# A one-hot's product with the token number, made by ScalarE instead of VectorE

## The diff under test

DVE now writes the plain one-hot of the low digit into a buffer of its own, `low`. ACT multiplies it by the token's number (a scale for each partition) into the first half of `hot_lo`; DVE multiplies it by the tile's number into the second half and makes the one-hot of the high digit as before. PE waits for both. DVE rewrites `low` for the next piece after both products of the last one. ACT's products come in one run ahead of the first group's list, and then one after the second of an expert's four pairs of Gelus and one after the fourth pair. The zeros for a store to HBM come from a constant that was there already.

```diff
+        low = sb("onehot_low_plain", [P, HOT, PW], BF16)
-        zeros = sb("tap_zeros", [P, 2, P])
...
             def compact(g, piece):
                 pe.wait_ge(hot_ready, PIECES * g + piece + 1)
+                pe.wait_ge(token_ready, PIECES * g + piece + 1)
...
+            def token_products(g, piece):
+                s = piece % 2
+                if PIECES * g + piece >= 2:
+                    act.wait_ge(compacted, PIECES * g + piece - 1)
+                act.wait_ge(low_ready, PIECES * g + piece + 1)
+                act.activation(hot_lo[:, s, :, 0, :], low[:, :, :], ACT.Copy, scale=token_no[:, 0:1]).then_inc(token_ready, 1)
...
                 by_token(g)
+            for piece in range(PIECES):
+                token_products(0, piece)
             send_index(0)
...
                     m.then_inc(h_ready, 1)
+                    if n == 1 and e // EG + 1 < NGROUP and e % EG < 4:
+                        token_products(e // EG + 1, 2 * (e % EG))
                 search_step(e, 3 * (e % EG) + 2)
+                if e // EG + 1 < NGROUP and e % EG < 4:
+                    token_products(e // EG + 1, 2 * (e % EG) + 1)
...
-                low = hot_lo[:, s, :, 1, :]
+                by_tile = hot_lo[:, s, :, 1, :]
                 if part == 0:
...
                     if n >= 2:
                         dve.wait_ge(compacted, n - 1)
+                    if n:
+                        dve.wait_ge(hot_ready, n)
+                        dve.wait_ge(token_ready, n)
                     dve.wait_ge(step.sem, step.n)
+                    dve.tensor_tensor(low[:, :, :].rearrange("p n (r e) -> p n r e", e=EG),
+                                      view(lo[:, tiles, :], [EG, HOT], [0, RADIX], [1, EG]), numbers, ALU.is_equal).then_inc(low_ready, 1)
+                elif part == 1:
                     dve.tensor_tensor(hot_hi[:, s].rearrange("p n (r e) -> p n r e", e=EG),
                                       view(hi[:, tiles, :], [EG, HOT], [0, RADIX], [1, EG]), numbers, ALU.is_equal)
-                elif part == 1:
-                    dve.tensor_tensor(low.rearrange("p n (r e) -> p n r e", e=EG),
-                                      view(lo[:, tiles, :], [EG, HOT], [0, RADIX], [1, EG]), numbers, ALU.is_equal).then_inc(step.sem, 1)
-                    step.up()
-                elif part == 2:
-                    dve.wait_ge(step.sem, step.n)
-                    dve.tensor_scalar(hot_lo[:, s, :, 0, :], low, token_no[:, 0:1], None, ALU.mult).then_inc(step.sem, 1)
-                    step.up()
                 else:
-                    dve.wait_ge(step.sem, step.n)
-                    dve.tensor_tensor(low.rearrange("p n (r e) -> p n r e", e=EG), low.rearrange("p n (r e) -> p n r e", e=EG),
+                    dve.wait_ge(low_ready, PIECES * g + piece + 1)
+                    dve.tensor_tensor(by_tile.rearrange("p n (r e) -> p n r e", e=EG), low[:, :, :].rearrange("p n (r e) -> p n r e", e=EG),
                                       view(tile_no[:, tiles, :], [EG, HOT], [0, RADIX], [1, EG]), ALU.mult).then_inc(hot_ready, 1)
```

More of the change, by code:

```diff
@@ L1156, in experts @@
         pool_made, b1_turned, b1_ready = sem("expert_masks"), sem("b1_turned"), sem("b1_ready")
+        low_ready, token_ready = sem("low_ready"), sem("token_ready")
         hot_ready, compacted, masked_ready, index_ready = (sem(n) for n in ("hot_ready", "compacted", "masked_ready", "index_ready"))
@@ L1243, in pool_program @@
             pool.iota(back[:, :], [[1, 1]], base=P - 1, channel_multiplier=-1, allow_small_or_imprecise_dtypes=True)
-            pool.iota(odd[:, :], [[1, 1]], base=P - 1, channel_multiplier=-1)
-            pool.memset(zeros[:, :, :], 0.0).then_inc(step.sem, 1)
+            pool.iota(odd[:, :], [[1, 1]], base=P - 1, channel_multiplier=-1).then_inc(step.sem, 1)
             pool.wait_ge(step.sem, step.up())
@@ L1324, in sp_program @@
             sp.dma_start(b2n, b2.rearrange("e s k -> e (s k)")).then_inc(ld_b2, 16)
-            sp.dma_start(kernel_dram.rearrange("(k p) n -> p k n", p=P)[:, :, P:2 * P], zeros[:, :, :]).then_inc(st_zeros, 16)
+            sp.dma_start(kernel_dram.rearrange("(k p) n -> p k n", p=P)[:, :, P:2 * P], c.zero[:, :].rearrange("p (k n) -> p k n", k=2)).then_inc(st_zeros, 16)
             def weights(e):
@@ L1784, in dve_program @@
             for piece in range(PIECES):
-                for part in range(4):
+                for part in range(3):
                     onehots(0, piece, part)
@@ L1807, in dve_program @@
                     onehots(*hot, 2)
-                    onehots(*hot, 3)
                 search_step(e, n + 2)
@@ L1820, in dve_program @@
                     onehots(hot[0], hot[1] + 1, 2)
-                    onehots(hot[0], hot[1] + 1, 3)
         pool_program()
```

## The computation

```python
cap = int(1.5 * T / E)                      # T = 8192 tokens, E = 48: 256 slots per expert
logits = xf @ Wr.T
vals, idx = jax.lax.top_k(logits.T, cap)    # each expert picks its 256 tokens
w = softmax(vals)
xg = xf[idx]
h = gelu(einsum('ecd,esdm->ecsm', xg, W1) + b1)
y = einsum('ecsm,esmk->ecsk', h, W2) + b2
out = zeros_like(xf).at[idx].add(y * w)
```

## The kernel as it stood

| what | value |
|---|---|
| median of 3 runs | 2122.38 us (2109.41 to 2125.07) |
| profiled execution, its own time | 2112.81 us |
| profiled execution, span | 2110.3 us |
| PE busy | 1750.0 us, 83% |
| DVE busy | 1415.6 us, 67% |
| ACT busy | 824.5 us, 39% |
| POOL busy | 828.7 us, 39% |

### Profiler output for the unedited kernel

The page is one execution under the profiler, slowest core; times in us unless marked ns, Lnnn a source line. Parts: engine busy times, 40 slices in busy tenths (PEclk is TensorE's granted clock), DMA queues, the critical chain, the costliest instruction groups (busy, mean ns, idle before and its releaser), DMA issues. The chain is left out here.

```text
span 2110.3 us, 31083 instructions
## 1 busy us (share of the span) xinstructions
PE 1750.0 (83%) x11293; PEld 1334.0 (63%) x11293; DVE 1415.6 (67%) x3357; ACT 824.5 (39%) x1525; POOL 828.7 (39%) x871
## 2 busy tenths in 40 slices
PE   7888998899979996983348999999999730997998
PEld 4456776577657774761236777777887500885776
DVE  4556896689677876673877797978631148447774
ACT  2222443244324431341613444444466344115553
POOL 1210443135422552255011545444588566003544
PEclk8869998899989997895558999999999965998999
DMA  4010111101110111012421656565667560551111
GB/s 143 20 35 8 31 52 45 50 11 63 43 62 11 35 50 42 5 63 74 122 46 52 169 149 170 146 166 138 184 172 184 106 194 9 165 148 36 41 51 60
DMA packets 237635, 176.66 MB, mean 84 GB/s; under 512 B 81213, under 2 KB 231717, under 8 KB 237357
## 3 DMA queue, kind: packets, MB, share of 16 engines
q1 hardware_dynamic: 208968, 145.00, 23.4%
q0 software_dynamic: 18432, 27.54, 6.2%
q10 hardware_dynamic: 10084, 2.15, 0.5%
HBM read 133.39 MB, written 41.26 MB: 83 GB/s over the span
## 5 line engine op out<-in xcount | busy, mean ns | idle before, releaser
L1402 PE MATMUL ps<-late,w 128*128 128x256 f32 x1536 | 363.4, 387 | 2.9 <-ACT late L1561 2.9
L1402 PEld LDWEIGHTS ps<-late,w 128*128 128x128 f32 x1536 | 286.6, 193 | 40.6 <-ACT late L1561 5.3
L1298 POOL DMA_INDIRECT acc<-late,token_index x96 | 164.0, 1709 | 246.2 <-DVE late L1726 224.1
L1561 ACT ACTIVATE late<-ps,b_columns 128x256 f32<-128x256 f32 x384 | 158.8, 471 | 144.9 <-PE ps L1402 144.7
L579 POOL TENSOR_TENSOR numerators<-numerators,eps_kv_sum 128x272 f32<-128x272 f32 x64 | 48.7, 762 | 419.4 <-DVE numerators L1011 418.9
L1289 POOL DMA_INDIRECT gathered<-hrow,token_index x96 | 99.3, 1034 | 129.7 <-DMA token_index<-idx_dram 101.0
L949 DVE TENSOR_REDUCE key_max<-ps 128x8 f32<-128x512 f32 x128 | 82.4, 683 | 91.8 <-PE ps L700 91.5
L1726 DVE TENSOR_SCALAR late<-ps,gathered,inverse_sums 128x256 f32<-128x256 f32 x96 | 47.6, 538 | 129.3 <-PE ps L1426 124.6
L766 PEld LDWEIGHTS ps<-kv_blocks,query_featuresT 128*128 128x128 f32 x1024 | 124.8, 199 | 1.2 <-issue 1.0
L766 PE MATMUL ps<-kv_blocks,query_featuresT 128*128 128x34 f32 x1024 | 125.1, 279 | 0.0
L861 ACT ACTIVATE query_featuresT<-ps 128x512 f32<-128x512 f32 x128 | 75.5, 590 | 82.1 <-PE ps L756 82.1
(11 more groups left out here) (334 smaller groups left out, 4155.8 us busy)
## 6 DMA issues: line engine op xcount, KB each, us to landing
w<-in_L_ffn_W_dram SPq DMA_DIRECT2D x48, 1024.0 KB, 6.2
toeplitz_reversed<-kernel_dram SPq DMA_DIRECT2D x32, 512.0 KB, 4.0
w<-in_L_ffn_W_dram SPq DMA_DIRECT2D x48, 256.0 KB, 6.9
x_tiles<-in_L_attn_query_dram SPq DMA_DIRECT2D x16, 512.0 KB, 4.2
x_again<-in_L_attn_query_dram SPq DMA_DIRECT2D x16, 512.0 KB, 4.1
acc<-x_again SPq DMA_DIRECT2D x16, 512.0 KB, 2.9
hrow<-expert_in SPq DMA_DIRECT2D x16, 512.0 KB, 2.9
x_all<-acc SPq DMA_DIRECT2D x16, 512.0 KB, 8.3
```

What stands on the lines that cost most here:

```text
L1298: pool.indirect_dma_start(out=acc, out_offset=bass.IndirectOffsetOnAxis(idx[:, e // EG % 2, e % EG, t:t + 1], 0), in_=y[:, e % 3, t, :], i ...
L1402: m = pe.matmul(ps[HID[n % 3]][:, j % 2 * CAP:(j % 2 + 1) * CAP], w1[:, e % NW, j // 2 * KH + k, j % 2 * P:j % 2 * P + P], xgT[:, e % 2, k ...
L1561: m = act.activation(hT[:, e % 2, i, :], ps[HID[(4 * e + n) % 3]][:, i % 2 * CAP:(i % 2 + 1) * CAP], ACT.Gelu, bias=b1T[:, e * SK + i:e * ...
```

## Expected

DVE was taken to set the pace mostly where the change acts, with PE nearly as busy beside the search. Savings of 3.9 us at the start and 10 us in four groups made 13.9 us: 2108 us, between 2092 and 2122 us.

## Measured

Change in run time: -1.0%.

The changed kernel takes 2095.66 us, the median of 7 runs (2091.82 to 2106.5); the kernel before took 2118.89 us in the 7 runs beside it (2108.99 to 2125.2). The ratio is 0.9899, with a 95% interval of 0.9875 to 0.9924. In 13 further runs the kernel before had a median of 2114.0 us (2106.19 to 2127.77), so the size of the gain is known to a few us only. Between the two profiled executions the span fell by 20.3 us, from 2110.3 to 2090.0 us. DVE's busy time fell from 1415.6 to 1389.6 us and ACT's rose from 824.5 to 876.3 us.

A forecast was written before the change was run, and what follows sets the result against it.

The forecast's parts named there:

- the sum: Whole kernel: 3.9 us at the start plus 10 us in four groups, 13.9 us saved, giving 2108 us.
- DVE sets the pace where the change acts: First one-hots and search stretches: DVE paces most of the time, busy 21.8 of 24 us and 11.96 to 12.23 of 13.
- its limit: Four experts with search and one-hots: PE busy 47.5 of 52 us, 4.5 us open; ceiling 18 us over four groups.
- two thirds of DVE's saving there: Four groups with search and one-hots: 15.6 us of DVE work removed, counted as 10 us because DVE and PE wait mutually.
- The first list: First group's one-hots, nothing beside them: eight pieces at 0.486 us save 3.9 us, all on the path.
- one buffer for the plain one-hot would do: Each piece: ACT's product, about 1.05 us, is less than DVE's three remaining operations of about 0.69 us each.
- The last one-hots: Last one-hots, with no search beside them: nothing counted.
- The way to the slower side: In 20 experts ACT's products delay Gelus, costing PE up to 2 x 1.05 us each; 2145 us; slower by over 1%: 0.08.

## Looking back

### Why the prediction was right, and which sums were off

**The time came out inside the range, near its lower end, and on more of a gain than the sum had.** The prediction added up 13.9 us and gave 2092 to 2122 us; 2095.66 us were measured, a drop of 23.2 us between the medians. It held a time within 1% of the kernel before the likeliest, at 0.63; the measured ratio, 0.9899, lies on the edge of that. In the two profiled executions the expert stage, in which the change acts, became 16.5 us shorter. Another 3.8 us lie in stretches whose work is the same but for one memset of 0.3 us: the expert stage began 2.6 us earlier, and the part behind it was 1.2 us shorter. The rest of the 23.2 us is spread between executions, and so luck: over the changed kernel and its four variants the expert stage began between 1000.1 and 1014.7 us, in identical code.

**The main cause is DVE's time.** Below, a group is eight experts, and the steady groups are the second to the fourth, which have both the search and the one-hots. A list of tokens is built in eight pieces; the change took a product of 0.486 us from DVE in each, and with it a wait. With the product made on DVE once more beside ACT's, 2109.86 us were measured, 0.9969 of the kernel before. With the wait that used to stand behind it also put back, a steady group took 96.16 us; it took 96.30 us before the change and 94.00 us after it. The operation held DVE for 0.52 us from start to start, since the next one waited for its end; put back without that wait it held it for 0.40 us.

**That DVE sets the pace where the change acts was right, and so was its limit.** The prediction said that PE is nearly as busy as DVE in the experts that have both search and one-hots, and counted two thirds of DVE's saving there, 10 us in four groups, or 2.5 us each. The three steady groups gained 2.30 us each. In the four experts of such a group that build one-hots, DVE lost 4.0 us of work and the time fell by 1.8 us, because DVE then waited for PE's sums of the search counts (0.9 us before, 3.8 us after). With the first of these sums four matmuls later on PE, a steady group went from 94.00 to 92.18 us, with the same work on PE and DVE to within 0.2 us in those four experts.

**In the first group part of the gain is the clock's, which the sum did not have.** It gained 4.9 us, and 3.2 us of that lie in its first two experts. In the second expert PE was busy throughout and took 13.42 us at a granted clock of 0.88 before, and 11.75 us at 1.00 after; it ran at 1.00 in every variant of the changed kernel, also in 11.89 us with DVE's product and wait put back. In the first expert the clock was 0.70 before (25.67 us) and 0.80 after (24.10 us), but 0.71 (25.58 us) with only ACT's product moved one place later. So these 3.2 us do not follow from DVE's saving alone, and why the clock differed is open. That the four groups add up to 11.8 us, near the 10 us of the sum, is in part luck.

**The first list: a term too large.** For the list of the first group, which is built before the first expert with no search beside it, the prediction counted 8 x 0.486 = 3.9 us. It held that one buffer for the plain one-hot would do, because ACT's product, put at 1.05 us, is shorter than DVE's three operations (0.68 to 0.69 us each, of which its rows showed one). The list became 3.05 us shorter. ACT's product takes 1.148 us, and it is not to be compared with DVE's three operations: the plain buffer can be rewritten only when the product has ended, so a piece takes the one-hot, the product, and the hand-overs between them, 2.13 us, and DVE waits 0.24 us in each. No run had a second plain buffer. The nearest row, 1.053 us, was an exponential on f32 without a scale for each partition; which of these makes the difference was not tested. The Trainium skill, ScalarE: Activation LUTs, Rules for kernel authors, budgets about 0.3 us for an ACTIVATE whose bias is a column with one value for each partition, and 0.83 ns an element. An estimate from that for 1,024 elements is 1.15 us; here it is the scale that is such a column, and the trace agrees with 1.148 us.

**The last one-hots gave nothing, as said.** They are built in the fifth group, which has no search beside them; from its start to the last expert both kernels take 148.7 us.

**The way to the slower side came only in a small form.** It was that ACT's product would hold back the Gelus behind it and with them PE. In the four experts of a steady group PE waited 0.2 us for ACT, for a search count behind the product and not for a Gelu. With the first product of each expert one place later in ACT's order that wait was gone, and a steady group was 0.41 us shorter. The prediction gave this way 23 us in all at worst.

### What to carry to other kernels

Price an operation by the distance from its start to the next start, with the waits that hang on it, not by its duration. Where two engines hand results to each other inside a loop, as DVE and PE do in the search here, look at where the hand-over stands in each program once work has been taken off one of them: moving one sum by four matmuls gave 1.8 us in eight experts, nearly as much as the 2.3 us that this change gave. A buffer shared by producer and consumer made a loop of one operation of each and the hand-overs, 2.13 us here, although the producer's own three operations left it 0.24 us idle. And before a gain is put down to an edit, compare the granted clock of the stretch: 1.67 us of this one came where PE was busy all the time and only the clock differed.

### What the runs showed of the hardware

Waiting for the end of its own last operation cost DVE time: the same 0.48 us operation held DVE for 0.40 us when the next one did not wait for it and for 0.51 us when it did (medians of 48). The wait came back as 0.55 us in eight experts of a steady group (95.61 to 96.16 us). The Trainium skill, VectorE: DVE Perf Modes, The DRAIN you can't avoid, reports that a semaphore after each of eight copies cost nothing extra, and says too that a next operation that is not held starts earlier. The trace agrees with the second; the first does not carry over to this pair of operations, where the measured 0.11 us a piece decides.

The steady groups agree within 0.05 us inside one execution, while the expert stage, behind identical code in the changed kernel and its four variants, began anywhere between 1000.1 and 1014.7 us. In this kernel a difference of 2 us can be read from the steady groups, at a clock of 1.00, but not from a single whole time, nor from the first group, whose first expert took 24.10 us at a clock of 0.80 and, with only ACT's product moved, 25.58 us at 0.71.
